# A step's norms and gates moved between slots in a four-engine attention and expert pipeline

## The chip, the cores and the metric

The kernel runs on one core of a Trainium2 chip. The metric is the device time of one execution in microseconds; lower is better. Five things work side by side on the core, each through its own list of instructions in the order in which it is written: TensorE (matmuls, PE in the profile), VectorE (DVE), ScalarE (ACT), GpSimd (POOL) and SyncE (SP), which here only issues DMAs. They meet at semaphores, and a waiting instruction holds up everything behind it on its own engine.

## The reference

The input x is 32 sequences of 128 tokens of width 128, all fp32; the context is 32 sequences of 77 tokens of width 96. The layer has two halves.

```python
x = x + tanh(g_xattn) * cross_attention(layernorm(x), ctx)     # 16 heads of width 8
    # inside: xn = layer_norm(layernorm(x)), cn = layer_norm(ctx); q from xn; k, v from cn;
    #         softmax(q k^T / sqrt(8)) v
h = layernorm(x)                                               # 128 -> 8 experts, top 2
x = x + tanh(g_ffn) * sum over the 2 chosen experts e of
        softmax(top2 logits)[e] * (relu(h @ w1[e]) ** 2 @ w2[e])
```

The kernel computes all eight experts for every token and multiplies each by its gate, which is zero for the six that were not chosen.

## The kernel before

Four sequences make a group, so there are S = 8 groups. The program is one software pipeline over steps i = -2 to 9; each step has four slots j = 0 to 3, and in slot j of step i the engines work on several groups at once. `near[k]` is the sequence k slots ahead (`near[0]` has its attention computed now, `near[2]` and `near[3]` their scores and row maxima, `near[-1]` its result normalised, `near[-2]` is transposed and routed); `third` is group i + 2, whose inputs are normalised and projected; the experts run for group i - 2 in slots 0 and 1 (experts 4 to 7) and for group i - 1 in slots 2 and 3 (experts 0 to 3), two each slot, called `e[1]` and `e[2]`.

In one slot TensorE runs, in this order: the turn (transposing xn2 of `near[-2]`, line 554), the held output of an expert, the scores c, the 32 value matmuls (539), route (562), the scores d, parts of the transposed scores (516) between the two hidden layers of the experts (577 to 579), the turn of the maxima (501), then scores a and b of the next sequence (495) and the output of `e[1]` (584). The scores and other short results share two PSUM banks (`bank_ab`), handed out in a fixed order `AB_USES` which the change leaves alone; each use waits until the one before last has been read.

VectorE takes the row maxima b, c, d (line 965), the top two logits (1028), the split of the maxima (972, 975), the attention result of `near[-1]` as five pieces called `post`: reciprocal, scaling, x1 (the residual sum, 997), its statistics (1002) and moments (1006); then x_lo (1019), the gated products u of the two experts (1084), maximum a of the next sequence, and xn2 (1012). GpSimd makes the inverse root between moments and xn2 (1247, 1249). ScalarE exponentiates (791), squares u into hs (796), and evacuates what TensorE transposes: cnT (715), xnT (709), the maxima (722).

Once a step come three jobs. *Norms of group i + 2*: statistics of ctx and x on VectorE (`stats`, 891 to 906), their inverse roots on GpSimd (`norm_rstd`, 1238, 1240), the normalised cn and xn on VectorE (913, 923), their transposes on TensorE (421, 428) and projections in slot 3. *Gates of group i - 1* in slot 1: VectorE's gate work in seven pieces (`gating`, 1038 to 1073), the transpose (`gates_turn`, 566) into the PSUM bank `bank_h[0]`, the copy (`gate_rows`, 727), a store to DRAM and three broadcast loads `gb` (342, 349) that the gated products of slots 2 and 3 and of the next step wait for. *The sum of group i - 2* (`finish`, 1110) in slot 2. VectorE's jobs are generators, and `take(stage, n)` issues the next n pieces of one: the order of the `take` calls is the order on the engine.

In the first steps TensorE also runs matmuls without use (`keep_on`, 450) to stay busy, and ScalarE prepares the experts' weights in step -1, slot 2 (w1_hi, line 810; w2s, 812).

## Time and profile before

| | |
|---|---|
| time, three runs | 350.36 us median (349.61 to 351.17) |
| the profiled execution | 351.17 us, span 349.4 us |
| PE busy | 295.5 us, 85% |
| PEld busy | 239.3 us, 68% |
| DVE busy | 231.4 us, 66% |
| ACT busy | 180.9 us, 52% |
| POOL busy | 106.9 us, 31% |
| granted PE clock | 0.966 mean; by 40 slices, in tenths: `9996599999999999999999999999999999589999` |

The profile is of one execution. The span is the time between its first and last instruction; the 1.8 us around it belong to the execution too. Busy time is what an engine spends in its instructions; PEld is TensorE's loading of weights, which overlaps its matmuls. A slice of the clock is 8.7 us long; 9 is full rate. Ends of instructions in the trace overlap the next one's start by up to 0.2 us, so the time that an instruction takes from a queue is best read from start to start.

### The profile page before, as it was taken

Reading aid. Unit: us, or ns where it says so; the run is one execution under the profiler, and the core shown is the slowest. Engines: PE = TensorE matmul, PEld = TensorE weight load, DVE = VectorE, ACT = ScalarE, POOL = GpSimd, SP = SyncE. Lnnn points to the kernel's source line nnn. Section 1 sums busy time; section 2 is a strip of 40 time slices with the busy share of each in tenths; the row PEclk is TensorE's granted clock in tenths of the full one; section 3 lists DMA queues with packets and bytes.
Section 4 is the critical chain, followed back from the end, with each engine's and each line's share of the span. In section 5 each row is a group of like instructions: output and inputs, shape, how many; then the busy total and the mean of one; then the engine's idle time right before and its main releaser. Section 6 shows DMA issues by size and latency. Waiting matters only on the chain.

```text
span 349.4 us, 7799 instructions
## 1 busy us (share of the span) xinstructions
PE 295.5 (85%) x2823; PEld 239.3 (68%) x2823; DVE 231.4 (66%) x932; ACT 180.9 (52%) x410; POOL 106.9 (31%) x188
## 2 busy tenths in 40 slices
PE   0675989888899889989899989998999998897695
PEld 0434467666778777878687777877777787775484
DVE  5585377577848785888578857875566666334555
ACT  1243345555555565556555655566555565253373
POOL 6382454045303441253135213511312111010000
PEclk9996599999999999999999999999999999589999
DMA  3521131037435645473638363916292600610011
GB/s 74 165 53 32 44 90 48 3 59 125 160 133 89 91 122 200 87 96 109 212 71 113 108 214 58 123 67 214 51 130 67 212 6 5 232 42 0 2 32 30
DMA packets 18918, 32.92 MB, mean 94 GB/s; under 512 B 4921, under 2 KB 12058, under 8 KB 18880
## 3 DMA queue, kind: packets, MB, share of 16 engines
q1 hardware_dynamic: 14814, 24.71, 28.9%
q0 software_dynamic: 3216, 7.66, 9.5%
q8 instruction: 22, 0.36, 0.4%
q10 hardware_dynamic: 850, 0.05, 0.2%
q14 instruction: 16, 0.13, 0.2%
HBM read 21.04 MB, written 2.21 MB: 67 GB/s over the span
## 4 chain that ended last, share of the span: by engine, by line
PE 44%; DVE 29%; issue 10%; ACT 5%; POOL 4%; DMA 4%; DVEq 0%; POOLq 0%
PE y L584 10%; PE c L539 9%; DVE u L1084 6%; PE ab L495 4%; DVE negm L965 3%; PE ab L562 3%; POOL rs L1249 2%; DMA qs<-q_lo 2%; PE ab L437 2%; PE ab L554 2%; PE h L470 2%; PE ab L445 2%; DVE xn L1012 2%; DVE st L1002 2%; PE ab L428 2%
## 5 line engine op out<-in xcount | busy, mean ns | idle before, releaser
L965 DVE TENSOR_REDUCE negm<-ab 128x4 f32<-128x308 f32 x128 | 60.4, 474 | 51.0 <-PE ab L495 50.7
L791 ACT ACTIVATE p<-s 77x512 f32<-77x512 f32 x128 | 74.3, 583 | 21.1 <-PE s L516 20.9
L584 PE MATMUL y<-w2s,hs 128*128 128x128 f32 x448 | 61.8, 282 | 7.8 <-ACT hs L796 7.8
L584 PEld LDWEIGHTS y<-w2s,hs 128*128 128x128 f32 x448 | 56.2, 196 | 10.7 <-ACT hs L796 9.9
L516 PEld LDWEIGHTS s<-qs,ks 104*77 104x77 f32 x512 | 54.5, 151 | 13.2 <-issue 5.6
L516 PE MATMUL s<-qs,ks 104*77 104x128 f32 x512 | 57.9, 237 | 2.8 <-ACT p L791 2.7
L495 PE MATMUL ab<-ks,qs 96*128 96x312 f32 x128 | 50.3, 396 | 7.4 <-ACT cnT L715 1.8
L1247 POOL TENSOR_SCALAR rs<-mv 128x1 f32<-128x1 f32 x32 | 7.2, 224 | 127.1 <-DVE mv L1006 126.9
L796 ACT ACTIVATE hs<-u 128x512 f32<-128x512 f32 x56 | 34.4, 624 | 18.1 <-DVE u L1084 18.0
L1084 DVE SCALAR_TENSOR_TENSOR u<-h,gb 128x512 f32<-128x512 f32 x56 | 37.0, 674 | 1.2 <-PE h L579 0.6
L539 PE MATMUL c<-p,vs 77*32 77x128 f32 x1024 | 35.4, 280 | 0.0
L577 PE MATMUL h<-x_hi,w_lo 128*128 128x512 f32 x64 | 33.5, 524 | 0.0
L495 PEld LDWEIGHTS ab<-ks,qs 96*128 96x128 f32 x128 | 24.8, 194 | 11.6 <-issue 3.9
L777 ACT ACTIVATE oT<-c 128x256 f32<-128x256 f32 x32 | 12.3, 383 | 39.1 <-PE c L539 39.1
L539 PEld LDWEIGHTS c<-p,vs 77*32 77x32 f32 x1024 | 26.6, 111 | 5.2 <-issue 5.0
L1278 POOL DMA_DIRECT2D ks<-k_lo x32 | 18.3, 578 | 26.5 <-issue 16.0
L579 PE MATMUL h<-x_hi,w_hi 128*128 128x512 f32 x64 | 25.7, 401 | 0.0
L578 PE MATMUL h<-x_lo,w_hi 128*128 128x512 f32 x64 | 25.6, 401 | 0.0
L722 ACT ACTIVATE mT<-ab 32x128 fp32r<-32x128 f32 x32 | 8.4, 263 | 23.4 <-PE ab L501 23.2
L1249 POOL TENSOR_TENSOR rs<-rs,neg_half 128x1 f32<-128x1 f32 x32 | 18.2, 569 | 2.7
L554 PE MATMUL ab<-ident,xn 128*128 128x128 f32 x32 | 10.0, 312 | 9.5 <-DVE xn L1012 9.5
L1240 POOL TENSOR_TENSOR nrm<-nrm,neg_half 77x4 f32<-77x4 f32 (+1 forms) x16 | 17.3, 1083 | 1.3
(130 smaller groups left out, 499.6 us busy)
## 6 DMA issues: line engine op xcount, KB each, us to landing
gb<-gates_scratch SPq DMA_DIRECT2D x14, 768.0 KB, 5.9
gb<-gates_scratch SPq DMA_DIRECT2D x7, 512.0 KB, 4.3
qs<-q_hi SPq DMA_DIRECT2D x12, 256.0 KB, 5.7
ks<-k_hi SPq DMA_DIRECT2D x60, 39.0 KB
x_res<-in_x_dram POOLq DMA_DIRECT2D x8, 256.0 KB, 7.5
out_dram<-y_out POOLq DMA_DIRECT2D x7, 256.0 KB, 6.3
x_sb<-in_x_dram POOLq DMA_DIRECT2D x6, 256.0 KB, 4.9
qs<-q_lo SPq DMA_DIRECT2D x6, 256.0 KB, 7.5
```

What stands on the lines that cost most here:

```text
L495: nc.tensor.matmul(p[:, 0:J * NP].rearrange("t (i n) -> t i n", n=NP), qs[0:QR, par, c, T * j:T * j + T], ks[0:QR, par, c, :, NP * j:NP * ...
L516: mm = nc.tensor.matmul(p[0:N, T * i:T * i + T], ks[:, par, c, i, NP * j:NP * j + N], qs[:, par, c, T * j:T * j + T], start=True, stop=True)
L539: mm = nc.tensor.matmul(bank_c[VT * i:VT * i + VT, r:r + T], vs[:, par, j, NC * i + c, :], p32[:, m % LR, T * i:T * i + T], start=(c == 0) ...
L577: nc.tensor.matmul(p[:, :], w1_lo[:, e, :], x_hi[:, par, :], start=True, stop=False)
L578: nc.tensor.matmul(p[:, :], w1_hi[:, e, :], x_lo[:, par, :], start=False, stop=False)
L579: nc.tensor.matmul(p[:, :], w1_hi[:, e, :], x_hi[:, par, :], start=False, stop=True).then_inc(h_ready, 1)
L584: mm = nc.tensor.matmul(bank_y[:, D * b:D * b + D], hs[:, e % 2, T * b:T * b + T], w2s[:, e, :], start=(e == 0 and b == 0), stop=(e == E - ...
L791: nc.scalar.activation(p32[:, m % LR, :], src, ACT.Exp).then_inc(p_done, 1)
L796: nc.scalar.activation(hs[:, e % 2, :], u[:, e % 2, :], ACT.Square).then_inc(hs_done, 1)
L965: nc.vector.tensor_reduce(negm[:, :, c], bank_ab[bank][:, 0:J * NP].rearrange("t (i n) -> t i n", n=NP)[:, :, 0:N], AX.X, ALU.max, negate= ...
L1084: nc.vector.scalar_tensor_tensor(out=u[:, e % 2, :], in0=bank_h[e % 2][:, :], scalar=0.0, in1=gb[:, par, e, :], op0=ALU.max, op1=ALU.mult) ...
L1249: nc.gpsimd.tensor_tensor(rs2[:, 1:2], rs2[:, 0:1], neg_half[:, 0:1], ALU.pow).then_inc(post_p, 1)
```

## The change

The change reorders instructions on four engines; none is added or dropped.

- **VectorE.** `stats` of slot 0 (two pieces of it formerly between the maxima b, c and d, one late) goes wholly behind the x1 statistics. cn (formerly between the maxima of slot 1) and xn (of slot 2) both go to slot 2 behind the x1 statistics, around the gated product of `e[1]`. The gate pieces are spread: three, then x1 and its statistics, two, then the moments, the gated products, and the last two. In every slot the moments now precede the gated product of `e[1]`, and in slot 2 `finish` precedes x1.
- **GpSimd.** `norm_rstd` goes from slot 0, behind `rstd`, to the start of slot 2 (step -1 keeps it in slot 0).
- **TensorE.** In slot 2 the transposes of cn go from before the second hidden layer to behind the last transposed scores, and those of xn behind the output of `e[1]`; in slot 1 `gates_turn` goes behind the output of `e[1]` and scores b.
- **ScalarE.** In slot 2 the square of `e[1]` goes ahead of cnT's evacuation and of the fourth exponential; in slot 1 `gate_rows` goes behind the next sequence's first exponential.

```diff
@@ TensorE, one slot
                     if near[2]:
                         max_turn(*near[2])
-                    if j == 2 and third:
-                        transpose_ctx(third[0])
...
                     if e[0] is not None:
                         output_of(sf, pf, e[0])
+                    if j == 2 and third:
+                        transpose_ctx(third[0])
                     if near[3]:
                         scores(*near[3], 0)
...
                     if near[1]:
                         scoresT(*near[1], 0)
-                    if j == 1 and spread(i - 1):
-                        gates_turn(i - 1)
                     if e[1] is not None and j != 2:
                         output_of(sf, pf, e[1])
                     if near[3]:
                         scores(*near[3], 1)
...
+                    if e[1] is not None and j == 2:
+                        output_of(sf, pf, e[1])
                     if j == 2 and third:
                         transpose_x(third[0])
-                    if e[1] is not None and j == 2:
-                        output_of(sf, pf, e[1])
+                    if j == 1 and spread(i - 1):
+                        gates_turn(i - 1)
@@ ScalarE, one slot
                     if near[0]:
                         exponent(*near[0], 2)
-                    if j == 2 and third:
-                        evacuate_ctxT(third[0])
-                    if e[1] is not None and j != 2:
+                    if e[1] is not None:
                         squared(sf, e[1])
                     if j == 3 and third:
                         (evacuate_q if i >= 0 else split_query_rows)(*third)
+                    if j == 2 and third:
+                        evacuate_ctxT(third[0])
                     if near[0]:
                         exponent(*near[0], 3)
-                    if j == 1 and spread(i - 1):
-                        gate_rows(i - 1)
-                    if e[1] is not None and j == 2:
-                        squared(sf, e[1])
                     if e[2] is not None:
                         squared(sf, e[2])
                     if j == 2 and third:
                         evacuate_xT(third[0])
                     if j == 1 and near[1]:
                         exponent(*near[1], 0)
+                    if j == 1 and spread(i - 1):
+                        gate_rows(i - 1)
@@ VectorE, one slot
-                    prepare, ahead = none, none
+                    prepare = none
                     if j == 0 and third and i >= 0:
                         prepare = stats(*third)
-                        ahead = prepare if i > 0 else none
-                    if j == 1 and third and i >= -1:
-                        ahead = normalise_ctx(*third)
                     if j == 2 and third and i >= -1:
-                        ahead = normalise_x(*third)
+                        prepare = chained(normalise_ctx(*third), normalise_x(*third))
...
                     take(top_scores)
-                    take(ahead)
                     take(top_scores)
-                    take(ahead)
                     take(top_scores)
...
                     if near[-2]:
                         low_x(*near[-2])
-                    take(gating, 3)
-                    if j in (2, 3):
-                        take(post)
-                        take(post)
+                    take(gating)
+                    take(gating)
+                    take(top_scores)
                     if j == 2 and exists(i - 2) and not last(i - 2):
                         finish(i - 2, par)
-                    if j == 2:
-                        take(post)
-                    if j == 3:
-                        take(prepare)
-                        take(post)
+                    take(gating)
+                    take(post)
+                    take(top_scores)
+                    take(post)
+                    take(gating)
+                    take(gating)
+                    take(prepare, 2 if j == 2 else 1)
+                    take(post)
                     if e[1] is not None and not (i >= S and near[-2] and not near[-1]):
                         gated_or_weighed(sf, pf, e[1])
-                    take(gating, 4)
-                    take(post, 3)
-                    take(prepare)
+                    take(prepare, 2 if j == 2 else 1)
...
                     if e[2] is not None and not last(sf):
                         gated(sf, pf, e[2])
+                    take(prepare)
+                    take(prepare)
+                    take(gating)
+                    take(gating)
+                    take(prepare)
+                    take(gating)
                     take(prepare)
@@ GpSimd, one slot
-                    if (i, j) == (-1, 0) and third:
+                    if j == (0 if i == -1 else 2) and third:
                         norm_rstd(third[0], "ctx")
                         norm_rstd(third[0], "x")
...
                     if near[-1]:
                         rstd(*near[-1])
-                    if j == 0 and i != -1 and third:
-                        norm_rstd(third[0], "ctx")
-                        norm_rstd(third[0], "x")
```

## Rows read from the trace of the kernel before

**Rows 1.** The page's head.
```profile
span 349.4 us, 7799 instructions
```
**Rows 2.** Busy time, slots 0 to 3 of step 4: stretch, length, busy by engine, clock.
```profile
177.93:185.90 7.97, 7.21 (x81) 6.21 (x81) 6.90 (x34) 4.27 (x10) 3.11 (x8) 1.00 0.69 113
185.90:195.18 9.28, 8.50 (x89) 7.19 (x90) 7.48 (x38) 5.70 (x16) 4.46 (x7) 1.00 0.54 72
195.18:203.88 8.70, 7.84 (x88) 6.93 (x89) 6.66 (x23) 5.18 (x12) 2.89 (x5) 1.00 0.63 170
203.88:213.51 9.63, 8.85 (x86) 6.92 (x84) 5.60 (x19) 5.72 (x13) 1.80 (x4) 1.00 0.38 142
```
**Rows 3.** Instructions in time, VectorE, slot 0: start, duration, line, tiles, [idle before].
```profile
178.18 0.72 DVE L891 BATCH_NORM_STATS2 c_st<-ctx_sb 77x6 f32<-77x96 f32 x4
...
179.73 0.86 DVE L897 BATCH_NORM_STATS2 x_st<-x_sb 128x6 f32<-128x128 f32 x4
180.91 0.48 DVE L965 TENSOR_REDUCE negm<-ab 128x4 f32<-128x308 f32 x1 [0.32 <-PE ab L495]
...
184.90 0.47 DVE L965 TENSOR_REDUCE negm<-ab 128x4 f32<-128x308 f32 x1
185.50 0.34 DVE L1012 TENSOR_SCALAR xn<-x,mv,rs 128x128 f32<-128x128 f32 x1
```
**Rows 4.** The same of VectorE, slot 1.
```profile
191.07 0.68 DVE L1084 SCALAR_TENSOR_TENSOR u<-h,gb 128x512 f32<-128x512 f32 x1
...
194.78 0.35 DVE L1012 TENSOR_SCALAR xn<-x,mv,rs 128x128 f32<-128x128 f32 x1
```
**Rows 5.** The same of TensorE, slot 1 from its turn to the next.
```profile
185.90 0.33 PE L554 MATMUL ab<-ident,xn 128*128 128x128 f32 x1 [0.76 <-DVE xn L1012]
...
193.33 1.16 PE L584 MATMUL y<-w2s,hs 128*128 128x128 f32 x8
...
195.18 0.33 PE L554 MATMUL ab<-ident,xn 128*128 128x128 f32 x1 [0.55 <-DVE xn L1012]
```
**Rows 6.** The same of VectorE, slot 2.
```profile
199.33 0.28 DVE L1019 TENSOR_TENSOR x_lo<-xT,x_hi 128x128 fp32r<-128x128 f32 x1
...
200.06 0.67 DVE L1110 TENSOR_TENSOR y_out<-x,y 128x512 f32<-128x512 f32 x1
...
200.74 1.25 DVE L1084 SCALAR_TENSOR_TENSOR u<-h,gb 128x512 f32<-128x512 f32 x2
```
**Rows 7.** The same of TensorE, slot 2.
```profile
202.53 0.63 PE L428 MATMUL ab<-ident,xn 128*128 128x128 f32 x4 [0.86 <-DVE negm L965]
```
**Rows 8.** DMA issues of the gates: size, median us to landing.
```profile
gb<-gates_scratch SPq DMA_DIRECT2D x7, 512.0 KB, 4.3
...
gates_scratch<-gatesT SPq DMA_DIRECT2D x7, 16.0 KB, 1.4
```
**Rows 9.** Instructions in time, VectorE, slot 2 of step 1.
```profile
93.86 1.29 DVE L1084 SCALAR_TENSOR_TENSOR u<-h,gb 128x512 f32<-128x512 f32 x2 [0.58 <-DMA gb<-gates_scratch]
```
**Rows 10.** The same in step -1: VectorE's cn, ScalarE's weights and cnT.
```profile
24.60 1.04 DVE L913 TENSOR_SCALAR cn<-ctx_sb,c_mv,nrm 77x96 f32<-77x96 f32 x4 [0.52 <-POOL nrm L1240]
...
30.43 1.04 ACT L810 ACTIVATE w_hi<-w_in 128x1024 fp32r<-128x1024 f32 x1
...
32.41 0.59 ACT L715 ACTIVATE cnT<-ab,vec 96x308 f32<-96x308 f32 x1
```
**Rows 11.** The same of ScalarE, slot 2 of step 7.
```profile
307.90 0.59 ACT L791 ACTIVATE p<-s 77x512 f32<-77x512 f32 x1 [1.29 <-PE s L516]
```
**Rows 12.** Busy time, two stretches in which TensorE waited (columns as rows 2).
```profile
295.00:299.00 4.00, 2.00 (x15) 1.67 (x16) 2.57 (x11) 2.48 (x5) 1.31 (x3) 0.90 0.05 12
321.00:325.00 4.00, 2.20 (x13) 1.38 (x11) 2.72 (x9) 0.64 (x2) 0.79 (x2) 1.00 0.00 0
```
**Rows 13.** Busy time, slot 2 of steps 6 and 7 (columns as rows 2).
```profile
266.36:274.29 7.93, 7.17 (x80) 6.23 (x81) 5.63 (x19) 4.21 (x10) 1.62 (x3) 1.00 0.38 128
298.56:310.06 11.50, 10.82 (x76) 9.19 (x77) 3.68 (x12) 3.87 (x9) 1.58 (x3) 0.57 0.55 205
```

## The prediction

> **What bounds the kernel now.** I read the page's head first (span 349.4 us [rows 1]; the execution itself took 351.17), then the chain of waits, which changes engine every microsecond or so and names no single bound, then busy time by stretch. One step of the steady part (i = 4) is cut at the four turns, the matmul that transposes xn2: slots of 7.97, 9.28, 8.70 and 9.63 us, 35.58 together [rows 2]. TensorE is busy over 90% of each slot, VectorE for 6.90, 7.48, 6.66 and 5.60 us. So TensorE is nearly the bound, but every slot closes with a fixed VectorE sequence: four maxima, of which the last (d) waits for a TensorE score matmul that stands behind route; then, with no idle, everything up to xn2, and the next slot's turn waits for xn2. VectorE has spare time ahead of d (d itself begins after 0.32 us of waiting in slot 0, even with the statistics there [rows 3]) and next to none behind it. In slot 0 the maximum a begins at 184.90 and xn2 at 185.50 [rows 3], and the turn at 185.90 [rows 5]. The question for each moved VectorE instruction is which side of d it ends up on.
>
> **Slot 0, steps 2 to 5: slower.** The statistics of x and ctx stood between b, c and d: 0.65 us (the spacing behind 0.72) and 0.77 us (behind 0.86) [rows 3]. Both go behind d: 1.42 us more in the closing sequence. Against it stands what that sequence now waits: moments of x1 move ahead of the gated product, so GpSimd's root is ready early, and the 0.2 us between the end of a and xn2 and about 0.15 us inside the x1 statistics go. Floor of the added time 0.8, ceiling 1.4; I put xn2 at 186.46, +0.95. TensorE's next output waits for the later square meanwhile; that stays inside this. Four steps: **+3.8**. In step 1 there is no expert work and slot 1 then waits for a qs transfer that doesn't move with it; 0. The rsqrt of the norms (GpSimd) moves from slot 0 to the start of slot 2, past one root and the loads of step i+3; GpSimd is busy 2.89 of the 8.70 us of slot 2 [rows 2], the roots are asked for 5 us into it, and they take 2.6: 0, and no more than these 2.6 once if it were late.
>
> **Slot 1, steps 2 to 5: a little faster.** The two pairs of cn leave, but they stood ahead of d: nothing from that. Behind low_x comes the gate work, u at 191.07 in its middle, and xn2 at 194.78 [rows 4]. With gates cut into pieces around the x1 chain, the sum of VectorE work is the same, the moments come an estimated 1.3 us earlier (they no longer stand behind u, 0.6, and half of the gate work) and xn2 at about 194.2. What is late next is the expert product: u is now behind the moments, at about 192.2, its square ends at 193.6 instead of letting the y matmul begin at 193.33 [rows 5]. From there 0.9 of output, 0.25 of scores and the moved gates_turn lead to a turn at 194.9 against 195.18. I take -0.3 (between 0 and -0.6): **-1.2**. Queued behind the square on ScalarE are an exponential (needed only in the next slot) and gate_rows, which comes about 1.5 us later.
>
> That copy starts the gates' way through DRAM. Copy to landing of the first part is 1.4 us for the store and 4.3 for the broadcast [rows 8], so it lands at 200.4 to 201.2 where u of expert 0 will be asked at about 201.4: hidden with little to spare in steps 2 to 5. It isn't hidden in step 1, where VectorE waited for exactly this transfer, 0.58 us, today [rows 9].
>
> **Slot 2, steps 2 to 5: slower.** The pairs of xn stood ahead of d; they and cn now stand behind it. low_x begins at 199.33, then y_out's sum, and the two u at 200.74 [rows 6]. The new order behind low_x is y_out 0.6, x1 0.3, statistics 0.2, four cn 0.96, moments 0.1: u of expert 0 at 201.7 instead of 200.74. Then ScalarE squares it (0.63, to 203.0) and only then evacuates cnT (to 203.5), which today stands ahead of it; the second score matmul needs that bank, begins at 203.55 and is followed by the output (0.89) and the x transposes (0.46), so the turn comes at 205.1. On VectorE xn costs 1.04, u 0.6, a 0.4, xn2 and b, which ends at 205.1 too: two chains agree. Today the transposes start at 202.53 behind a wait of 0.86 for a [rows 7], and the turn is at 203.88 [rows 2]. That is +1.2, with 0.6 (if ScalarE's order costs nothing) and 2.0 (all four cn and xn added) as the ends: **+4.8**. By the same sums step 0, which has no experts but an xnT evacuation that closes the slot, takes +1.0, and step 1, with u held by the gates' transfer 0.9 us later, +1.2: **+2.2**. Slot 3 keeps its order on every engine.
>
> **The beginning: faster.** In step -1 the cn work (1.04 us from 24.60, waiting 0.52 for GpSimd's root) stands ahead of the first maxima, and xn between them; the chain goes on to the row maxima, their copy, w1_hi at 30.43, w2s, and cnT only at 32.41 [rows 10]. VectorE is free at 24.08. Without cn and xn in front, a and b end near 25.1, c and d follow their score matmuls to 26.4, and m_parts is done near 27.0; the experts' copies begin at 27.7 (their inputs were asked for before 9 us) and cnT at 29.7. Everything after shifts: **-2.7**, between 0 and -3.5.
>
> **The end: faster.** In step 7 slot 2 the square stands behind an exponential that waits 1.29 us for its scores [rows 11]; now it is ahead, about -1.1. Its slot 1 gives -0.3, its slot 0 (gated product behind the x1 chain) +0.4. Step 6 gives -0.3 net. In step 8 the last gates no longer stand before the last u: -0.9 with the earlier root. Together **-2.2**, ends 0 and -3.5.
>
> Sum: 3.8 + 4.8 + 2.2 = 10.8 added; 1.2 + 2.7 + 2.2 = 6.1 (rounded) removed; **+4.6 us**. On the profiled execution's own 351.17 that is 355.8. This execution was the slowest of three, 0.8 above the median 350.36, so I put the same difference on the median: 355.0.
>
> **Rivals.**
> *TensorE loses its full clock in the new gaps.* Slot 0 would have some 1.0 us of idle before the output and 0.8 before the turn with 1.15 busy between; slot 2 0.75 and 1.0. The one fall in the later run came behind a stretch with 2.00 of 4.00 us busy; another with 2.20 of 4.00 was not followed by one [rows 12], and my slots resemble both. The price of one fall: slot 2 of step 6 takes 7.93 us at 1.00, slot 2 of step 7 11.50 at 0.57 [rows 13], +3.6. Two falls: 362.2. Against it: the slots are repeated four times each, and today's idle never tripped one there. Chance 0.2. The Trainium skill (TensorE: Matmul & The Clock Gate, Part 1: The HAM clock gate) says that the low clock is the default state and activity releases it; by that rule the added idle is the thing to fear, and the trace agrees, with 0.57 granted after the half-idle stretch.
> *The opening keeps its clock too.* TensorE's slices of the page fall to 0.6 and 0.5 between 26 and 44 us; if the denser opening avoids it, I estimate 4 us more from the row that prices a fall, 351.0, no change. For: the idle ahead of the row maxima goes. Against: a new wait, of about 1.6 us, for cnT behind the experts' copies comes in its place. Chance 0.15.
> *Faster: TensorE at 90% is the real limit, and the moved VectorE work is covered.* Then the 10.8 are nil and the gains stay: 344.2. It decides from the point where the moves cost under 6.1 us, 57% of my sum, that is when VectorE can hand over xn2 and the square late without a turn waiting. For: in slot 2 VectorE idled before slot 3's scores, and a closing wait of only 0.2 us in slot 0 shows the engines balanced. Against: the turn follows xn2 within 0.4 us in slots 0 and 1 today. Chance 0.1.
> *The norms' move does nothing in steady state and only the ends change* is the middle of this, 347 to 351; chance 0.05.
>
> **Numbers.** Forecast as worked out 0.5, its own range 352 to 358. About 0.5% (1.8 us) is what a measurement of this kernel can tell from no change: under 348.6 is faster, over 352.1 slower. Faster: the covered rival and a sliver, 0.12. Same: the opening's rival and the low edge of the forecast, 0.2. Slower: the rest, 0.68. The range 348.8 to 362.5 leaves out the covered case below and more than two falls above.
>
> **What would show it.** After: slot 0 of steps 2 to 5 near 8.9 us with xn2 directly behind a; slot 1 near 9.0 with gates_turn after the second scores; slot 2 near 9.9 with a TensorE wait for cn and another for cnT; slot 3 unchanged; w1_hi begun before 28 us. Step length 37.4 against 35.58. I am wrong in kind if the step is no longer than 35.6, and wrong in size if the clock is below 1.00 anywhere in steps 2 to 5.

## The result and the profile after

The changed kernel takes 366.09 us in the median of four runs (362.04 to 373.72), against 349.99 us of the kernel before (347.27 to 351.17). The ratio is 1.0376, 95% interval 1.0268 to 1.0487; this ratio and those below are formed without the slowest executions of either kernel, in which TensorE's clock was lower still (here mean 0.937 and 0.924, against 0.969 in the profiled one), so they can be smaller than the quotient of the medians. The forecast was 355.0 with a range to 362.5: slower as forecast, but by 16.1 us in the medians, and by 11.1 us between the two profiled executions (spans 360.5 and 349.4 [rows 1]), where the sum said 4.6.

The page of the changed kernel, head, TensorE's busy time and its granted clock by slice:

```profile
span 360.5 us, 7799 instructions
...
PE 296.0 (82%) x2823; PEld 242.1 (67%) x2823; DVE 230.1 (64%) x932; ACT 180.8 (50%) x410; POOL 107.7 (30%) x188
...
PEclk9997899999899999999999989999999999989899
```

The work is the same and TensorE's busy time has not grown (296.0 us, 295.5 before), so nearly all of the 11 us is idle time. The clock's fall at the start is shallower (0.7 and 0.8 in place of 0.6 and 0.5), the one near 300 us is shallower too, and new dips stand near 95 and 215 us and at the end.

Busy time of the changed kernel in slots 0 to 3 of step 4, the row that answers to [rows 2], and under it slot 2 of step 5 and slots 1 and 2 of step 1; columns as there:

```profile
184.67:193.53 8.86, 7.29 (x80) 6.22 (x81) 6.66 (x34) 4.39 (x10) 2.85 (x6) 1.00 0.73 116
193.53:202.54 9.01, 8.48 (x90) 7.30 (x90) 6.25 (x33) 5.59 (x15) 3.39 (x5) 1.00 0.42 60
202.54:213.49 10.95, 8.64 (x90) 7.66 (x89) 7.92 (x27) 4.71 (x12) 4.31 (x8) 0.93 0.67 221
213.49:224.07 10.58, 9.80 (x85) 7.87 (x84) 5.61 (x19) 6.29 (x13) 1.82 (x4) 0.91 0.11 42
...
241.92:251.82 9.90, 7.95 (x91) 6.93 (x89) 7.75 (x27) 4.72 (x12) 2.83 (x5) 1.00 0.42 161
78.90:86.86 7.96, 7.03 (x75) 5.90 (x76) 5.54 (x32) 4.84 (x13) 2.91 (x5) 1.00 0.59 92
86.86:98.64 11.78, 8.33 (x83) 7.34 (x82) 6.79 (x25) 4.54 (x11) 3.98 (x7) 0.89 0.64 213
```

Slot 0 is 8.86 (forecast 8.9), slot 1 9.01 (9.0). Slot 2 is 9.90 in step 5, the forecast's 9.9, but 10.33, 10.56 and 10.95 in steps 2 to 4, and 11.78 in step 1 where 9.5 was forecast. Slot 3, where nothing was to change, is 9.66 to 9.76 for 9.62, and 10.58 in step 4, where the clock is 0.91.

VectorE at the end of slot 0, step 4, of the changed kernel:

```profile
190.86 0.86 DVE L895 BATCH_NORM_STATS2 x_st<-x_sb 128x6 f32<-128x128 f32 x4
191.64 0.67 DVE L1082 SCALAR_TENSOR_TENSOR u<-h,gb 128x512 f32<-128x512 f32 x1
192.23 0.36 DVE L901 BATCH_NORM_AGGREGATE c_mv<-c_st 77x2 f32<-77x6 f32 x4
192.52 0.34 DVE L904 BATCH_NORM_AGGREGATE x_mv<-x_st 128x2 f32<-128x6 f32 x4
192.78 0.44 DVE L963 TENSOR_REDUCE negm<-ab 128x4 f32<-128x308 f32 x1
193.14 0.33 DVE L1010 TENSOR_SCALAR xn<-x,mv,rs 128x128 f32<-128x128 f32 x1
193.40 0.47 DVE L963 TENSOR_REDUCE negm<-ab 128x4 f32<-128x308 f32 x1
```

No row has an idle time in brackets: the statistics stand in the closing sequence, and xn2 (L1010) follows maximum a (the first L963) directly, as the forecast's first step says.

What it did not see is the gates. Step 3 of the kernel before, from the end of slot 1 into slot 2: the gates' store (L342) and broadcast (L349) on SyncE's queue, GpSimd's loads of ctx and x (L1258, L1259):

```profile
158.36 0.33 SPq L342 DMA_DIRECT2D gates_scratch<-gatesT  x1
159.22 0.86 POOL L1258 DMA_DIRECT2D ctx_sb<-in_ctx_dram  x1
159.76 0.34 SPq L349 DMA_DIRECT2D gb<-gates_scratch  x1
160.09 0.80 POOL L1259 DMA_DIRECT2D x_sb<-in_x_dram  x1
```

The same, and the first u, in step 3 of the changed kernel (its loads are L1257 and L1258):

```profile
163.04 0.86 POOL L1257 DMA_DIRECT2D ctx_sb<-in_ctx_dram  x1
163.90 0.78 POOL L1258 DMA_DIRECT2D x_sb<-in_x_dram  x1
...
164.94 0.33 SPq L342 DMA_DIRECT2D gates_scratch<-gatesT  x1
...
167.58 0.34 SPq L349 DMA_DIRECT2D gb<-gates_scratch  x1
...
171.42 0.69 DVE L1082 SCALAR_TENSOR_TENSOR u<-h,gb 128x512 f32<-128x512 f32 x1 [0.43 <-DMA gb<-gates_scratch]
```

SyncE issues the broadcast as soon as the store has landed, so the distance from L342 to L349 is the store: 1.40 us before, 2.64 after. The order of the transfers has turned round, from both sides. Counted from the start of slot 1 the store goes out 1.4 to 1.5 us later (its turn and copy were moved), and GpSimd's loads go out 1.3 us earlier (they stand behind the root, which now gets its moments earlier). In the kernel before, in steps 2 to 4, the store goes 0.9 us ahead of the ctx load and takes 1.4, and the first part of the broadcast, beside the loads, takes 5.0 to 5.4; in the changed kernel the store goes 1.0 us behind the x load and takes 2.5 to 2.8, and the broadcast 3.5 to 3.8. The pair is no longer than it was (6.4 to 6.8 us before, 6.3 to 6.5 after), but it starts later. The chain of the changed kernel, the two transfers in steps 1 and 4 (start, length; steps 2 and 3 are alike):

```profile
87.36 2.81 DMA gates_scratch<-gatesT
90.18 3.70 DMA gb<-gates_scratch
...
203.03 2.52 DMA gates_scratch<-gatesT
205.57 3.73 DMA gb<-gates_scratch
```

In the kernel before neither is on the chain in steps 2 to 5. VectorE's u waits for gb 1.99 us in step 1 and 0.30, 0.43 and 0.25 in steps 2 to 4. What the wait does to TensorE, from its instructions in time, step 1 and step 4 of the changed kernel:

```profile
95.80 0.48 PE L495 MATMUL ab<-ks,qs 96*128 96x312 f32 x1 [3.00 <-ACT cnT L715]
```
```profile
209.04 0.47 PE L421 MATMUL ab<-ident,cn 77*96 77x77 f32 x4 [1.06 <-DVE cn L911]
211.22 0.41 PE L495 MATMUL ab<-ks,qs 96*128 96x312 f32 x1 [1.25 <-ACT cnT L715]
```

and its busy time and clock around the second (core-wide columns as [rows 2]):

```profile
208.00:210.00 2.00, 0.93 (x9) 0.79 (x9) 1.75 (x8) 0.00 (x0) 0.65 (x2) 1.00 0.54 184
210.00:212.00 2.00, 0.78 (x6) 0.78 (x7) 2.00 (x8) 1.89 (x4) 1.00 (x2) 1.00 1.04 335
212.00:214.00 2.00, 2.00 (x12) 2.00 (x12) 0.71 (x3) 0.61 (x2) 0.00 (x0) 0.51 0.99 366
```

TensorE was busy 0.93 and 0.78 of 2 us, then got 0.51 of its clock (its lower level, 1.2 GHz). cnT's evacuation stands behind the square on ScalarE, the square behind u, u behind gb: one late transfer holds the whole row. A fall did not follow every such pair of waits: steps 2 and 3 have 1.06 and 1.31, and 1.05 and 1.44, and kept the full clock.

The two spans differ as follows, cut at the turns (L554); the last three columns are described below: a second profile of the changed kernel (an execution of 368.29 us), the kernel before with the beginning's part alone, whose profiled execution had no fall of the clock behind the opening, and the changed kernel with the gates' way freed.

| us | before | changed | forecast of the difference | changed again | beginning only | gates' way free |
|---|---|---|---|---|---|---|
| to the first turn | 57.57 | 54.76 | -2.7 | 55.49 | 55.45 | 56.09 |
| rest of steps 0 and 1 | 49.09 | 53.88 | +2.2 | 54.99 | 49.24 | 52.02 |
| steps 2 to 5 | 142.45 | 152.94 | +7.4 | 157.63 | 142.68 | 149.67 |
| steps 6 and 7 | 68.07 | 66.10 | -1.3 | 65.56 | 64.10 | 63.70 |
| step 8, slot 0, and the rest | 32.2 | 32.8 | -0.9 | 32.8 | 32.2 | 33.2 |

("First turn" is that of slot 2, step 0.) The excess over the forecast is 2.6 us in steps 0 and 1, 3.1 in steps 2 to 5, and 1.5 in step 8 and behind; to the first turn and in steps 6 and 7 the changed kernel is 0.1 and 0.7 better than forecast.

### The profile page after: what moved, and what is told of

Same layout as the page of the kernel before. It is cut to its first block, busy times and chain, and to the rows that moved or that the text cites. A ratio compares the mean times of both kernels' runs of the same rounds, so it can differ in the third digit from the quotient of the medians.

```text
span 360.5 us, 7799 instructions
## 1 busy us (share of the span) xinstructions
PE 296.0 (82%) x2823; PEld 242.1 (67%) x2823; DVE 230.1 (64%) x932; ACT 180.8 (50%) x410; POOL 107.7 (30%) x188
## 4 chain that ended last, share of the span: by engine, by line
PE 44%; DVE 24%; DMA 11%; ACT 8%; issue 6%; SPq 2%; DVEq 0%; ACTq 0%
PE y L584 12%; PE c L539 7%; DMA gb<-gates_scratch 5%; DVE u L1082 5%; PE ab L495 5%; ACT hs L796 3%; DMA gates_scratch<-gatesT 3%; DMA qs<-q_lo 2%; PE ab L562 2%; PE ab L437 2%; DVE negm L963 2%; PE ab L445 2%; PE h L470 2%; PE ab L428 2%; SPq L317 1%
## 5 line engine op out<-in xcount | busy, mean ns | idle before, releaser
L963 DVE TENSOR_REDUCE negm<-ab 128x4 f32<-128x308 f32 x128 | 60.3, 474 | 73.3 <-PE ab L495 73.0
L584 PE MATMUL y<-w2s,hs 128*128 128x128 f32 x448 | 66.1, 294 | 17.0 <-ACT hs L796 16.9
L584 PEld LDWEIGHTS y<-w2s,hs 128*128 128x128 f32 x448 | 59.9, 206 | 20.6 <-ACT hs L796 20.3
L516 PEld LDWEIGHTS s<-qs,ks 104*77 104x77 f32 x512 | 53.5, 148 | 12.5 <-issue 4.9
L516 PE MATMUL s<-qs,ks 104*77 104x128 f32 x512 | 56.8, 234 | 2.7 <-ACT p L791 2.6
L539 PE MATMUL c<-p,vs 77*32 77x128 f32 x1024 | 34.6, 276 | 0.0
L577 PE MATMUL h<-x_hi,w_lo 128*128 128x512 f32 x64 | 33.2, 519 | 0.0
L1252 POOL TENSOR_TENSOR gt<-gt,neg_half 128x4 f32<-128x4 f32 x7 | 8.1, 1163 | 46.3 <-DVE gt L1042 46.3
L421 PE MATMUL ab<-ident,cn 77*96 77x77 f32 x32 | 4.0, 252 | 17.3 <-DVE cn L911 17.3
```

The costliest lines, as they stand in the source:

```text
L516: mm = nc.tensor.matmul(p[0:N, T * i:T * i + T], ks[:, par, c, i, NP * j:NP * j + N], qs[:, par, c, T * j:T * j + T], start=True, stop=True)
L539: mm = nc.tensor.matmul(bank_c[VT * i:VT * i + VT, r:r + T], vs[:, par, j, NC * i + c, :], p32[:, m % LR, T * i:T * i + T], start=(c == 0) ...
L577: nc.tensor.matmul(p[:, :], w1_lo[:, e, :], x_hi[:, par, :], start=True, stop=False)
L584: mm = nc.tensor.matmul(bank_y[:, D * b:D * b + D], hs[:, e % 2, T * b:T * b + T], w2s[:, e, :], start=(e == 0 and b == 0), stop=(e == E - ...
L963: nc.vector.tensor_reduce(negm[:, :, c], bank_ab[bank][:, 0:J * NP].rearrange("t (i n) -> t i n", n=NP)[:, :, 0:N], AX.X, ALU.max, negate= ...
```

## The experiments

All were timed in four sets, each beside the kernel before; its median was 351.17, 350.36, 351.05 and 350.52 us in them. Ratios and intervals are against it.

### The first set: which moved part costs

**The changed kernel again.**

> The changed kernel again, beside the kernel before on the same chip, to see how its own executions spread. Theory (moved VectorE work, the gates' transfer and falls of TensorE's clock together): the fast ones near 362.5 us and a spread of several us that goes with the granted clock, as 362.0 to 373.7 did, since the falls come and go with the idle gaps. Rival (the extra time is all fixed work): executions within 2 us of each other.

368.29 us (361.91 to 371.17), ratio 1.0350 (1.0254 to 1.0445). The times lie in two groups, near 362 and near 370. One of the second group was profiled, and it shows where the 6.0 us between them go: 4.7 of them to steps 2 to 5, 1.1 to steps 0 and 1. Behind the opening the clock falls eight times there, four times in the first profile. Slot 2 of step 5, which took 9.90 at 1.00 in the first:

```profile
247.03:258.33 11.30, 9.35 (x90) 8.37 (x89) 7.76 (x27) 4.73 (x12) 2.83 (x5) 0.85 0.55 194
```

The waits of TensorE in that slot are the same in both (1.05 or 1.06 us for cn, 0.89 for cnT), with none of u for gb. The program is the same, and the fall costs 1.4 us. Slot 1 of step 4 likewise takes 10.52 at 0.84 in place of 9.01.

**Statistics of slot 0 back between the maxima.**

```diff
                     take(top_scores)
+                    take(ahead)
                     take(top_scores)
+                    take(ahead)
```

(`ahead` is `stats` again, for i > 0.)

> The changed kernel with only the statistics of slot 0 put back between the maxima b, c and d. Theory (a VectorE instruction behind maximum d is paid in full, one ahead of it is free): slot 0 of steps 2 to 5 returns from 8.86 to 8.0 us, that of step 1 by 0.4; 3.9 us less than the changed kernel, about 358.5. Rival (slot 0 is long because TensorE's output waits for the later square): slot 0 stays above 8.5, under 1.5 us gained.

361.09 us, ratio 1.0238 (1.0141 to 1.0335). Slot 0 of steps 2 to 5 is 8.03, 8.00, 7.99 and 7.99, as in the kernel before: the term of slot 0 is the statistics and nothing else. The ratio is 3.9 us below the changed kernel's, as expected; the median, 361.1, didn't reach the 358.5. u still waits 3.4 us for gb in four places, and the clock fell in steps 1, 2 and 4, in step 4 with no wait of u for gb.

**Statistics and norms back, the rest as changed.**

```diff
+                    if j == 1 and third and i >= 0:
+                        ahead = normalise_ctx(*third)
+                    if j == 2 and third and i >= 0:
+                        ahead = normalise_x(*third)
```

> The changed kernel with statistics, roots, cn and xn where they were in steps 0 and up, all ahead of maximum d (step -1 keeps the new order, and so do the gates, TensorE and ScalarE). Theory: slot 0 returns to 8.0; in slot 2 u of expert 0 is asked for about 1 us earlier than in the changed kernel, and the gates' transfer, which lands 6.8 us into the slot, then sets it: a wait of 0.8 to 1.2 us there and slots of 9.2 to 9.5 us; in all about 355 us. Rival (the transfer is hidden and only the moved work cost anything): slot 2 back at 8.7 and the whole at 347 to 349, faster than before.

362.94 us, ratio 1.0358 (1.0284 to 1.0432). This was the surprise: without any moved norm in the steady part, slot 2 is still 11.30, 11.17, 11.75, 9.97 and 10.13 in steps 1 to 5. VectorE's waits for gb in this version (sum in us, number, longest):

```profile
DVE u L1082 <- DMA gb<-gates_scratch: 5.9, 5, 2.1
```

With cn and xn out of the way u is merely asked for earlier, and waits for the gates instead: 4.7 of the 5.9 us lie in slot 2 of steps 1 to 4. The clock is 0.83, 0.91, 0.85 and 0.91 in slot 2 of steps 1, 2, 3 and 5, so part of these lengths is the clock's. Neither the theory's 355 nor the rival's 347 to 349 came out: the theory had the wait and not the falls.

**GpSimd's x and ctx loads of step i + 3 from slot 1 to slot 2.**

```diff
-                    if j == (3 if i == -1 else 1) and i > -2 and exists(i + 3):
+                    if j == (3 if i == -1 else 2) and i > -2 and exists(i + 3):
```

> The changed kernel with GpSimd's loads of x and ctx for step i+3 moved from slot 1 to slot 2, behind the root. Theory (the gates' store takes 2.5 to 2.8 us instead of 1.4 because it is now issued just behind the 256 KB load of x and queues behind it): the store is back at 1.4 us in steps 1 to 4, u waits under 0.8 us in step 1 instead of 1.99 and not at all in steps 2 to 4; 2.5 to 4 us less, about 359. Rival (the store is slow for another reason): store and wait as in the changed kernel, no change.

359.23 us, ratio 1.0229 (1.0139 to 1.0319). The store takes 1.4 us again in steps 1 to 4, u waits for gb 0.25 us in step 1 and not at all in steps 2 to 5, and slot 2 is 8.78 in step 1 and 9.89, 9.91, 9.91, 9.91 in steps 2 to 5, the forecast's 9.9. The gates in this version, step 1:

```profile
87.22 1.41 DMA gates_scratch<-gatesT
88.65 3.34 DMA gb<-gates_scratch
```

It was issued 0.14 us earlier than in the changed kernel and landed 1.5 us earlier; the only difference is that GpSimd's ctx load (115.5 KB) and x load (256 KB) aren't issued ahead of it. Which of the two does it this version can't tell, since both were moved. The Trainium skill (DMA: Bandwidth & Descriptors, Issuing engines are not separate DMA queues) says that transfers started by different engines run on the same DMA engines and interleave; the trace agrees: the store is issued by SyncE and the loads by GpSimd, and the store still loses 1.4 us beside them.

### The second set: clock, ScalarE's order, the beginning, the gates

**Three matmuls without use (128x256 each) ahead of scores b in slot 2, steps 1 to 5.**

```diff
+                    if j == 2 and near[-1] and 1 <= i <= 5:
+                        pe.wait_ge(post_d, at(POST, G * near[-1][0] + near[-1][2], "scaled"))
+                        keep_on(bank_c, 3)
```

> The changed kernel with three 128x512 matmuls on the identity, whose result nobody reads, put ahead of scores b in slot 2 of steps 1 to 5, so that TensorE is busy while it waits for cnT and for hidden of the next step. Theory A (what the forecast missed is half made of falls of TensorE's clock in the gaps of slot 2): no granted clock below 1.00 is left in slots 2 and 3 of steps 1 to 5, the slot of step 1 falls from 11.8 to about 10.5, the others stay at 10 to 10.6 since the wait for gb is untouched, and the time falls from 362 to about 359, above all the scatter from run to run becomes less (the slow ones of 368 to 373 go). Rival B (the clock is a result of the slow program and not its cause): the fillers cost their own length, 3 x 0.25 us in five steps, and the time is 362 to 366.

(They are half as wide as the 128x512 that the expectation names.) 363.34 us (361.72 to 364.29), ratio 1.0394 (1.0332 to 1.0457). Half of theory A holds: slot 2 of step 1 falls from 11.78 to 10.25, slot 2 of the others is 10.08 to 10.31 with the full clock, and the times scatter by 2.6 us where those of the changed kernel scatter by 9 to 12. The median doesn't come down to 359: the wait for gb stays, the fillers cost 0.2 us where there was no fall to save, and falls remain in slot 3 of step 0, in slot 1 of step 3 and at the end. By the time alone, rival B's 362 to 366 was right. The clock in slot 2 makes the scatter of the changed kernel and some 3 to 5 us of its medians (366.09 and 368.29, here 363.34), not the bulk of its loss.

**cnT's evacuation ahead of the square in slot 2.**

```diff
+                    if j == 2 and third:
+                        evacuate_ctxT(third[0])
                     if e[1] is not None:
                         squared(sf, e[1])
```

> The changed kernel with ScalarE's evacuation of cnT ahead of the square of expert 1 in slot 2, as in the kernel before. Theory A (cnT isn't late by ScalarE's order but by the norms moved behind the maxima, and the square is what PE then waits for): TensorE waits less for cnT (3.00 us in step 1, 1.25 in step 4) but the output of expert 1 comes later by the wait of ScalarE for the four transposes; slot 2 of steps 2 to 5 stays within 0.3 us of 9.9, the time within 1.5 us of the changed kernel's 362. Rival B (the order on ScalarE is a term of its own): slot 2 falls by 0.4 us or more in five steps, time 359 to 360.

361.69 us, ratio 1.0328 (1.0246 to 1.0411): no difference from the changed kernel that can be told (1.0376, interval from 1.0268). Slot 2 is 10.83, 10.20, 9.95 and 9.90 in steps 2 to 5, where the changed kernel has 10.33, 10.56, 10.95 (with a fall) and 9.90; step 2 lies outside the 0.3 us around 9.9 of theory A, with a wait for gb of 0.81. In step 5, where nothing is late, the order makes no difference at all: ScalarE's order is no term of its own in the steady part, theory A.

**The beginning alone, on the kernel before.**

```diff
-                    if j == 1 and third and i >= -1:
+                    if j == 1 and third and i >= 0:
                         ahead = normalise_ctx(*third)
-                    if j == 2 and third and i >= -1:
+                    if j == 2 and third and i >= 0:
                         ahead = normalise_x(*third)
+                    if j == 2 and third and i == -1:
+                        prepare = chained(normalise_ctx(*third), normalise_x(*third))
...
+                    if i == -1 and j == 2:
+                        take(prepare, 4)
```

(The last two lines stand behind x_lo.)

> The kernel before with one part of the change alone: the norms of step -1 (cn and xn of the second step's data) go from among the maxima of slots 1 and 2 to slot 2 behind them. The forecast's term for the beginning was -2.7 us and the changed kernel's first turn came 2.8 us earlier (54.76 against 57.57). Theory A (the gain of the beginning is worth its whole size by itself, since nothing of it rests on the other parts): first turn at 54.8 to 55.3, all later slots within 0.1 us of the kernel before's, time 347.4 where the kernel before has 350.2. Rival B (the earlier beginning is given back in steps 0 and 1, where weights and loads set the pace): slots of steps 0 and 1 together longer by 1.5 us or more, time 349 to 350.

348.27 us (345.51 to 351.28), ratio 0.9973 (0.9924 to 1.0021), which alone doesn't exclude zero. The trace shows the gain: the first turn at 55.45 against 57.57, steps 0 and 1 longer by only 0.15. It showed more. Slot 2 of step 7 in this version:

```profile
296.86:304.35 7.49, 6.44 (x76) 5.62 (x77) 3.61 (x12) 4.06 (x9) 1.59 (x3) 1.00 0.78 279
```

Nothing in that slot was touched, yet it takes 7.49 us at full clock where [rows 13] have 11.50 at 0.57. The 11.50 of the kernel before was a matter of that execution, 4.0 us that come or don't come, and the forecast took a gain from it.

**The gates' turn, copy and pieces early, the rest as changed.**

```diff
+                    if j == 1 and spread(i - 1):
+                        gates_turn(i - 1)
                     if e[1] is not None and j != 2:
                         output_of(sf, pf, e[1])
```

> The changed kernel with the gates' way put back to where it was in slot 1: the turn of the gates ahead of TensorE's output of expert 1 and scores b, ScalarE's copy ahead of the square of expert 2, and all pieces of the gating on VectorE ahead of the next moved pieces. The norms and the x load stay as changed. Theory A (the missed term is that the gates' store is issued behind GpSimd's 256 KB x load and takes 2.5 to 2.8 us in place of 1.4): the store is issued ahead of the load and takes 1.4 to 1.6 us, gb has landed before u of expert 0 needs it, slot 2 of steps 2 to 5 is 9.9 and not 9.9 to 10.95, slot 2 of step 1 is under 10, time 357 to 359. Rival B (the transfer is late whatever its order, by its own length of 5.5 to 6 us): the wait of u for gb stays over 2 us in sum, time 361 to 363.

362.31 us (356.92 to 364.34), ratio 1.0247 (1.0142 to 1.0351). u waits for gb only once, 1.15 us in step 1, and slot 2 is 9.90, 9.91 and 9.90 in steps 3 to 5. The store isn't back at the 1.4 to 1.6 us of theory A, though: it takes 2.3 to 2.4 in steps 1 to 4. It is issued 0.1 us ahead of the x load (0.5 in step 1), but behind the ctx load, which is now early as well (0.8 us in steps 2 to 4), so a store behind the ctx load is slow too, and what brings gb in time is the earlier start. But slot 2 of step 2 is 11.28, at 0.85 of the clock, with no wait for gb in it. TensorE's waits there are these:

```profile
134.16 0.47 PE L421 MATMUL ab<-ident,cn 77*96 77x77 f32 x4 [1.05 <-DVE cn L911]
135.99 0.63 PE L495 MATMUL ab<-ks,qs 96*128 96x312 f32 x1 [0.90 <-ACT cnT L715]
```

These are the gaps that the moved norms make by themselves. Steps 3 to 5 have the like without a fall, and step 5 of the changed kernel's second profile has the like with one. So A is right on the wait and misses in the store's time, in step 1 (10.36 for under 10) and in the whole: the gaps alone can bring a fall, in some executions and places.

### The third set: the sum, the end, the scatter

**The gates' way freed from both sides** (early gates and late loads together: the edits of those two versions).

> The changed kernel with the way of the gates freed from both sides: the turn, the copy and the gating's pieces early in slot 1, and GpSimd's x load in slot 2. Theory A (with the gates' transfer out of the way the rest of the change costs what the forecast gave for it, in steps 1 to 5 at least): slot 2 at 9.9 in steps 2 to 5 and under 9 in step 1, slot 0 at 8.85, slot 1 at 8.9, no wait for gb, clock not below 1.00 in steps 1 to 5; time 357 to 359, of which 1.5 to 3 us are the end's loss and the rest the forecast's. Rival B (the gaps that the moved norms open are enough to let TensorE's clock fall without any wait for gb): falls remain in steps 1 to 5, slots of 10.5 us and more, time 360 to 363.

354.13 us (352.18 to 357.21), ratio 1.0147 (1.0062 to 1.0232). Busy time in slots 0 to 3 of step 4 of this version:

```profile
182.97:191.83 8.86, 7.29 (x80) 6.22 (x81) 6.66 (x34) 4.38 (x10) 2.85 (x6) 1.00 0.73 117
191.83:200.72 8.89, 8.61 (x89) 7.31 (x90) 6.25 (x33) 5.47 (x16) 3.17 (x5) 1.00 0.42 60
200.72:210.63 9.91, 7.96 (x90) 6.94 (x89) 7.76 (x27) 4.72 (x11) 4.28 (x8) 1.00 0.51 168
210.63:220.38 9.75, 9.00 (x86) 7.03 (x84) 5.60 (x19) 6.26 (x13) 2.06 (x5) 1.00 0.37 122
```

8.86, 8.89, 9.91 and 9.75 make 37.41; the forecast said 8.9, 9.0, 9.9 and a step of 37.4. Steps 2 to 5 cost 7.2 us more than those of the kernel before, against 7.4 forecast. This is the steady part that the forecast described, though with GpSimd's loads in a place where the change doesn't have them. Slot 3 is 0.1 us longer than forecast and slot 1 as much shorter, and the two cancel. In steps 1 to 5 of this profile falls remain only in step 1 (slot 0 8.04 at 0.79, slot 2 9.96 at 0.87), one more stands in step 8. The version with early gates alone showed one in step 2 behind the same gaps, so whether it comes there differs between executions. The time lies below the 357 to 359 of theory A.

**The change's order in steps 6 to 9 alone, on the kernel before.**

```diff
-                    if e[1] is not None and j != 2:
+                    if e[1] is not None and (j != 2 or i >= 6):
                         squared(sf, e[1])
```

(likewise the gates' turn and copy, and VectorE's order behind x_lo, for i >= 6)

> The kernel before with the change's order on VectorE, ScalarE and TensorE in steps 6 to 9 alone, where nothing of the statistics and norms is left to move. The forecast gave the end -2.2 us. Theory A (that sum was made against an execution of the kernel before in which TensorE's clock had fallen in step 7, slot 2: 11.50 us there, 7.49 in the execution of the version with the beginning alone; without the fall the change's order is a loss): steps 6 and 7 take 65 to 66 us where they take 64.1 without a fall, the turn of step 8's slot 0 comes 1.1 us later (10.6 against 9.5), the time is 1.5 to 3 us above the kernel before's 350.2. Rival B (the forecast's sum, -1.1 by the square ahead of the exponential and -0.9 by the gates out of the way of the last u): time 347.5 to 348.5.

351.90 us (348.88 to 353.09), ratio 1.0058 (1.0018 to 1.0098): a loss, of 2 us by the ratio and 0.9 by the medians. Slot 2 of step 7 and slot 0 of step 8 of this version, and then slot 0 of step 8 in the version with the beginning alone:

```profile
299.63:308.88 9.25, 7.07 (x77) 6.27 (x76) 3.80 (x12) 3.98 (x10) 1.58 (x3) 0.92 0.70 230
316.92:327.22 10.30, 8.04 (x72) 6.77 (x71) 3.79 (x12) 2.09 (x5) 0.78 (x2) 0.87 0.00 0
```
```profile
311.47:320.98 9.51, 7.04 (x72) 5.57 (x71) 3.73 (x12) 2.10 (x5) 0.79 (x2) 1.00 0.00 0
```

Slot 0 of step 8 is longer by 0.8 us, and its clock is 0.87: where the old order has two waits of TensorE for hs, 1.42 and 1.05 us, the changed one has a single one of 2.26. In the version with three fillers a slot, the same slot in the change's order kept the full clock and took 9.01 us, less than the old order's 9.51. So the order itself is a gain of 0.5 there, and the clock that falls in it takes more than that away: in the nine other profiles with the change's order it is 0.84 to 0.87 in this slot. The one that kept it had its fall in the slot ahead (slot 3 of step 7, 8.60 us at 0.82), so the two slots together are longer than in the old order there too, 17.61 against 16.63.

**The beginning, and the change's order of slot 1 on VectorE without the moved gates' turn.**

```diff
                     take(gating, 3)
+                    if j == 1:
+                        take(post, 2)
+                        take(gating, 2)
+                        take(post)
```

> The kernel before with two parts of the change: the norms of step -1 behind the maxima, and in slot 1 alone the change's order on VectorE (the pieces of x1's chain among the pieces of the gating, ahead of the gated product of expert 1); the gates' turn and copy stay where they were. Theory A (both parts are gains by themselves, 0.3 us in each slot 1): first turn at 54.8 to 55.5, slot 1 of steps 2 to 6 at 8.90 to 9.0 where the kernel before has 9.25 to 9.29, the other slots unchanged, time 346.5 to 347.5. Rival B (x1's chain among the gates delays the gates' store, and the store then falls behind the x load): slot 2 longer by more than slot 1 gains, time 349 to 352.

346.96 us (342.35 to 348.70), ratio 0.9896 (0.9780 to 1.0013). Slot 1 of steps 2 to 6 is 8.87 to 8.90. Part of it is given back: u waits for gb 2.6 us in five places, slot 2 of step 5 is 9.14 where it was 8.70. Here too the moments are earlier, so GpSimd's ctx load goes out 0.8 us ahead of the store in steps 2 to 4, and the store takes 2.1 to 2.2.

**The beginning, and fillers at the two waits of step 7, slot 1.**

```diff
+                    if (i, j) == (7, 1):
+                        pe.wait_ge(post_d, at(POST, G * near[-1][0] + near[-1][2], "scaled"))
+                        keep_on(bank_c, 3)
```

> The kernel before with the beginning's part of the change, and in slot 1 of step 7 three matmuls on the identity ahead of the gates' turn and three ahead of the turn of xn2, where TensorE waits 0.88 and 1.12 us for VectorE. Theory A (the times of the kernel before lie in groups near 346.5, 350 and 354 because its clock falls in some executions in the slot behind these waits, for 4.0 us: 11.50 against 7.49): with the gaps filled that fall doesn't come, median 344 to 346, highest under 350. Rival B (the scatter is from the opening, at 28 to 42 us, or from elsewhere): median 348 as without the fillers, the same scatter of 345.5 to 351.

346.30 us (344.66 to 349.07), ratio 0.9949 (0.9902 to 0.9997). Seven of twelve times lie from 344.6 to 346.8 and five from 348.2 to 349.1; with the beginning alone three of twelve lie under 346 and three above 350. The highest group is gone, as theory A has it, and a second group stays: in the profiled execution falls are in slot 3 of step 0, 11.59 us in place of 9.12, and in slot 2 of step 1, 9.93 in place of 8.31. The version with the end alone, which leaves step 1 as it was, has 9.74 at 0.89 there. So there are at least three places of chance: step 0, step 1 (where u waits for gb in the kernel before too) and step 7.

### The fourth set: the gates alone, and a version that beats both

**The gates' part alone, on the kernel before,** slot 1 of steps 1 to 5.

```diff
                     take(gating, 3)
+                    if j == 1 and 1 <= i < 6:
+                        take(post, 2)
+                        take(gating, 2)
+                        take(post)
...
+                    if j == 1 and spread(i - 1) and i < 6:
+                        gates_turn(i - 1)
```

(The turn stands at the end of TensorE's slot; the copy on ScalarE and the last pieces of the gating are moved likewise.)

> The kernel before with the gates' part of the change alone, in slot 1 of steps 1 to 5: the pieces of x1's chain among the gating's, the last gating pieces behind the gated product of expert 2, the gates' turn at the end of TensorE's slot and the copy behind ScalarE's exponential. Statistics, norms, beginning and end stay as in the kernel before. Theory A (the gates' transfer has next to no slack in the kernel before either, so that this part is a loss by itself): the store is asked for 3.5 us later and takes 2 us or more in place of 1.4, u of expert 0 waits for gb in slot 2 for 1.5 to 2.5 us in each of steps 1 to 5, slot 1 gives back 0.3 us, the time is 4 to 8 us above the kernel before's. Rival B (the late gates hurt only beside the moved norms, which load VectorE's slot 2): the wait of u stays under 0.5 us and the time within 1 us of the kernel before's.

357.44 us (355.16 to 362.26), ratio 1.0263 (1.0192 to 1.0335). It is 6.9 us above the kernel before, with no norm moved. VectorE's waits for gb (sum, number, longest), the chain in step 4, and slot 2 of steps 1, 4 and 2:

```profile
DVE u L1088 <- DMA gb<-gates_scratch: 6.0, 4, 2.6
```
```profile
201.99 2.67 DMA gates_scratch<-gatesT
204.69 3.65 DMA gb<-gates_scratch
```
```profile
88.88:100.22 11.34, 8.13 (x82) 7.21 (x81) 5.81 (x21) 5.39 (x12) 1.06 (x3) 0.86 0.62 221
...
201.50:212.76 11.26, 9.00 (x90) 8.11 (x89) 6.92 (x23) 5.57 (x13) 1.86 (x4) 0.87 0.69 215
127.01:137.02 10.01, 7.79 (x90) 6.88 (x89) 6.91 (x23) 5.48 (x13) 1.87 (x4) 1.00 0.65 195
```

Slot 2 of step 2 is 1.24 us over the 8.77 of the kernel before at full clock, for a wait of 1.25: that is the transfer alone. Steps 1 and 4 lose 3.0 and 2.6: transfer and clock. Theory A stands, with smaller parts than it gave: the store goes out 1.5 us later and not 3.5, and the waits are 2.60, 1.25, 0.84 and 1.28 in steps 1 to 4 and none in step 5.

**The parts that gain, together:** the beginning, the order of slot 1, the fillers in step 7, and GpSimd's late loads of ctx and x.

> The kernel before with the beginning, the order of x1's chain in slot 1, the three fillers at each of the two waits in step 7, slot 1, and GpSimd's x load moved from slot 1 to slot 2. In the version without the fillers and with the load in slot 1, u waited for gb 2.6 us in 5 places. Theory A (the x load stands in the way of the gates' transfer there too): the wait goes to under 1 us in sum, slot 2 of steps 2 to 5 at 8.7 in place of 8.73 to 9.14, time 344 to 345.5. Rival B (the load in slot 2 collides with the k and q transfers of slot 3, or is late for the statistics of the next but one step): a slot lengthens by 0.5 us or more in each step, time 347 to 349.

343.77 us (342.71 to 349.65), ratio 0.9893 (0.9825 to 0.9962): faster than the kernel before by 1.1% (0.4 to 1.8), and than the changed kernel by 6% of the medians. Slots 0 to 3 of its step 4:

```profile
174.45:182.43 7.98, 7.21 (x80) 6.21 (x80) 6.91 (x34) 4.27 (x10) 3.11 (x8) 1.00 0.70 113
182.43:191.34 8.91, 8.62 (x90) 7.32 (x90) 7.21 (x37) 5.49 (x16) 4.28 (x6) 1.00 0.56 74
191.34:199.97 8.63, 7.77 (x90) 6.87 (x89) 6.79 (x23) 5.28 (x12) 2.67 (x5) 1.00 0.45 135
199.97:209.60 9.63, 8.85 (x87) 6.93 (x85) 5.61 (x19) 5.72 (x13) 2.38 (x5) 1.00 0.56 177
```

35.15 us in place of 35.58 [rows 2]; u waits for gb 0.7 us in sum. Slot 2 is 8.73, 8.64, 8.64 and 9.02 in steps 2 to 5: in step 5 GpSimd has no such load to issue, and the store takes 2.7 there all the same.

**The same with the loads left in slot 1.**

> As the combined version, with GpSimd's x load left in slot 1. It tells what the load's place is worth: by theory A this one is 0.8 to 1.2 us slower than the combined version, with u waiting for gb in slot 2; by rival B it is the faster of the two. Either way the fillers take the fall of TensorE's clock in step 7, slot 2, so that its time is below the 347.0 of the version without them: 345 to 346.

346.86 us (343.67 to 348.33), ratio 0.9923 (0.9882 to 0.9963). u waits 2.4 us, slot 2 of steps 1 and 2 is 10.17 and 10.79 where the combined version has 7.95 and 8.73. The loads' place is worth 3.1 us of the median here, more than the 0.8 to 1.2 expected; the clock of the two slots is 0.87, and 1.00 in every slot of the combined version from the first turn on. The intervals of the two ratios overlap; the waits do not. The fillers didn't pay in this order: step 7's slot 1 grew from 8.72 to 10.03 for 0.64 us less in slot 2, and the median stayed at that of the version without them.

## Why the prediction was wrong, step by step

**The sum.** The terms give 4.7, not 4.6 (10.8 less 6.1); nothing hangs on it.

**Slot 0, +0.95 each: right.** Measured 0.83, 0.92, 0.89 and 0.87, +3.5 in four steps, and gone when the statistics go back.

**Slot 1, -0.3 each: right.** -0.27 to -0.29, from the order of x1's chain; cn's leaving gives nothing, as said (8.95 with cn back among the maxima).

**The gates' transfer: the step that failed.** The forecast had the first part land at 200.4 to 201.2 against u's asking at 201.4, "hidden with little to spare in steps 2 to 5", and put the wait there at nothing. The copy's delay of 1.5 us and the asking were right (u is asked for 6.5 us into slot 2, as forecast). The length of the transfer was not. It was added up from the page's medians, 1.4 and 4.3 [rows 8]. In steps 2 to 4, where GpSimd's loads go beside it, store and broadcast together take 6.3 to 6.8 us, in the kernel before on the broadcast's side (1.4 and 5.0 to 5.4) and in the changed one on both (2.5 to 2.8 and 3.5 to 3.8). So in the kernel before gb came only 0.3 us ahead of u in step 4, landing near 200.5 for u at 200.74 [rows 6]. With 6.3 in place of 5.7 the landing becomes 201.0 to 201.8: up to 0.4 us of wait. Measured were 0.30, 0.43 and 0.25, and 1.99 in step 1, where the forecast had 0.9 us of delay. The sum named every instruction on the gates' way but not what else was issued at the new time, nor that the loads would come 1.3 us earlier through the moved moments. The rows that would have told were at hand: these broadcasts of steps 2 to 4, and the store of step 1 in the kernel before, issued at 88.20 beside the ctx load (88.18) and ahead of the x load (89.03), which takes 2.07 us; its wait of 0.58 [rows 9] was the only one exposed. The waits cost more than their own length, since cnT and the clock stand behind them: alone, this part costs 6.9 us on the kernel before. Freed of it, the changed kernel takes 354.1. That this is within 0.9 of the forecast's 355.0 is partly luck. Steps 2 to 5 agree (7.2 for 7.4), but in its profile the first turn gains 1.5 for the 2.7, steps 0 and 1 lose 2.9 for 2.2, steps 6 and 7 gain 4.4 for 1.3, most of it by the fall in the kernel before's profile, and step 8 and behind lose 1.0 where 0.9 was to be gained; and the late loads, which the change doesn't have, are a gain of their own.

**Slot 2, +1.2 each: right in size for the norms,** 9.90 to 9.91 in steps 2 to 5 wherever the gates are on time, and only there. Step 0 measured +0.87 for +1.0. Step 1 measured +3.5 for +1.2; with the loads late it is 8.78, +0.5, so 3.0 of it are the transfer with the clock behind it.

**The rival of the clock, given 0.2: a part of the outcome.** Falls came in steps 1 and 4, and the forecast's own test (below 1.00 anywhere in steps 2 to 5: wrong in size) struck. Many follow the wait for gb, since it lengthens the gap ahead of cnT; with the gates alone moved, steps 1, 3 and 4 fall with no moved norm at all. Others came without that wait, behind the norms' own gaps, as the rival had it: step 2 with early gates, step 4 with the statistics back, step 5 of the changed kernel's second profile. With fillers but late gates the time stays at 363. So transfer and clock were largely one mechanism, and were priced as two. The price was off as well: the forecast took 3.6 us for a fall from [rows 13], and in steps 2 to 5 one costs 1.4 to 1.5, but there were more of them than two. The Trainium skill (TensorE: Matmul & The Clock Gate, Part 1: The HAM clock gate) says that throttling is the default and activity releases it; the trace agrees, with 0.51 granted behind 1.71 us of work in 4. Steps 2 and 3 of the same execution, with waits at least as long, kept the full clock, so the price had to be one of chance.

**The beginning, -2.7: right in size.** 54.76 for 57.57 is -2.8; w1_hi begins at 28.47, half a microsecond later than the forecast's "before 28" (30.43 in the kernel before [rows 10]). Among the versions with this part the first turn lies between 54.44 and 56.09, and among those without it between 56.99 and 57.70, so up to 1.7 us of it is chance. The opening's fall was shallower too, a part of what the opening's rival had; its 4 us didn't come.

**The end, -2.2: wrong in sign.** Steps 6 and 7 read 2.0 us shorter, and step 8 and behind 0.6 longer. The reading of the first rests on the 11.50 us of [rows 13], a fall that the same code did not have in other executions; against 64.10 without it, the changed kernel is 2.0 longer, with falls in step 7 and a wait of 0.70 for gb in it. The order by itself is no loss there: with the gates' way free and the full clock the two steps take 63.70. With the change's end alone the kernel before is slower by 0.58%. The forecast used the 11.50 twice: as a price of a fall, which holds for this slot (4.0 measured) and not for others, and as if it were the kernel's fixed state.

**The rivals that it is faster or the same** needed the moves covered or a gain of 4 us in the opening; neither showed.

Not tried: the gates handed over by another way than through DRAM, or the broadcast cut so that u of expert 0 waits for less; the ctx load and the x load moved one at a time. Open: why one execution has a fall where another of the same program, with the same waits, has none.

## What to carry to other kernels

Before a small transfer is moved, list what else is issued within a few microseconds of its new place, on every queue, and price it from the instance in the trace that stands in such company, not from the median; and look whether the same change moves the other transfers too. Here a store that goes 1.5 us later and takes 1.2 us more, exposed in four places, cost 6.9 us together with the falls of the clock behind them. A stretch with a lowered clock in one profile is a price, not a fixed length: a gain is not to be read off it until a second profile shows it again. And a reordering of many parts is worth taking apart: two of its parts (the beginning, the order of slot 1) were gains, three (statistics, norms, gates) were losses, the end was one with the falls that came in it, and the gains with later loads beat the tuned kernel by 1.1%.
